# Peaks of the up and gate products taken by VectorE straight from PSUM in pairs, six row sums of h on ScalarE, and the gate tiles one step sooner

## The chip, the cores and the metric

The kernel runs on the 8 NeuronCores of one Trainium2 chip. All cores run the same program, each on 16 of the 128 sequences; no core waits for another. The metric is the device time in microseconds of the slowest core.

## The reference

```
def step(prev_h, xw_t): return tanh(xw_t + prev_h @ Wh)      # 32 steps, 128 sequences, width 128
xw = x @ Wx + b
x = act_qdq(hs)                                # one scale from the peak of |hs| over everything
up = act_qdq(x @ lpbq_dequant(w_up).T)         # 128 -> 384
gate = act_qdq(x @ lpbq_dequant(w_gate).T)
sig = fixed_qdq_u16(sigmoid(gate))
gate = act_qdq(gate * sig)
o = act_qdq(gate * up)
return x_in + o @ lpbq_dequant(w_down).T
```

`act_qdq` rounds to 16 bits with a scale from the largest magnitude of the whole tensor. So before `up` and `gate` can be rounded, the largest magnitude of both products over all 4096 tokens has to be known.

## The kernel before

Every core computes two recurrences. The exact one covers its own 16 sequences and the first 11 of 32 steps (`EXACT`); it reproduces the order of rounding of the reference and is long. The plain one covers all 128 sequences and is needed for the peaks only. The rest of the exact states and the whole of the output come in a second block (`feed_forward`), which starts on all engines together once all have ended the first.

One exact step t (0 to 10) goes like this. TensorE spreads the state into quarters (L481), VectorE multiplies them with a mask into `h_diag` (L261, two halves), TensorE makes four grid products for h (L380 to L387), ScalarE copies them (L517), VectorE runs two prefix scans for h (L747), TensorE adds the low products (L394), ScalarE copies these (L524) and negates the prefixes (L537, `negate`). VectorE then sums 16 rows of 383 links in two reductions (L757, `fold_h`). The same is done for x one step ahead, except that its rows are summed by ScalarE, one instruction and one read of its accumulator per row (L550, `fold_x`): four of them beside the grid copies of h, twelve behind the negations and the first two x grid copies. VectorE adds the bias (L761) when all 16 rows of x are summed, and ends the step with a chain of some 40 small instructions (`tanh`), the last of which split the new state (L741). Two x scans (L747) open and follow: the first stands ahead of `h_diag`, the second behind it.

Beside this chain each step does side work. Steps 0 to 2 do the plain recurrence; in step 3 the weights are turned and the states scaled; in step 4 VectorE takes a rounding bias off the tokens (`unbias_tokens`, L904, four instructions behind the h scans). Steps 4 to 7 compute 48 tiles of 128x512, up and gate, twelve a step: TensorE multiplies into one of two side banks (L440), ScalarE copies the magnitude to SBUF (L583), and in the next step VectorE takes the peak over six tiles at a time (L914, `tile_peak`, two of 3072 elements behind the h scans). In step 8 (`PEAK_STEP`) the peaks are joined, shared over the partitions by GpSimd (`share`, L356) and made into scales (`scale_products`). Steps 8 to 10 (`GATE_STEPS`) recompute the 24 gate tiles (L448) and round them (L591), 8, 10 and 6. Behind step 10 ScalarE does eight early sigmoids and magnitudes (`early_sigmoid`, L615, L619) behind a table load.

The engines' queues are in the order of the code. Side tiles are put into numbered slots of a step (`side_work`); the slots behind `GRID_SLOT + 1` lie between the x products at the end of the step.

Of the kernel before, what the change touches and what calls it, by code (L numbers as in the profile page):

```python
# [55 lines left out]
def exact_and_plain(nc, inp, shared):  # L56
# [5 lines left out]
    with ExitStack() as ctx:  # L62
# [18 lines left out]
        TILES_PER_STEP = 12  # L81
        TILES = 2 * M * NCH
        GATES = M * NCH
        TILE_STEPS = -(-TILES // TILES_PER_STEP)
# [9 lines left out]
        def step_tiles(t):  # L94

            if not 0 <= t - FIRST_TILE_STEP < TILE_STEPS:
                return 0
            return min(TILES_PER_STEP, TILES - TILES_PER_STEP * (t - FIRST_TILE_STEP))

        def tile_of(t, i):  # L100

            half = step_tiles(t) // 2
            q = TILES_PER_STEP // 2 * (t - FIRST_TILE_STEP) + i % half
            return i // half, q // NCH, q % NCH

        def tiles_before(t):
            return TILES_PER_STEP * (t - FIRST_TILE_STEP)

# [10 lines left out]
        def gates_in_slot(t, slot):  # L119

            step = GATE_STEPS.index(t)
            if step == 0:

                parts = [range(0), *(range(k, k + 1) for k in range(2)), range(2, 6), range(6, 7), range(7, NCH)]
                return parts[max(0, slot - SLOTS_PER_STEP + len(parts))]
            first = (NCH, NCH + SLOTS_PER_STEP - 1, GATES)
            return [first[step - 1] + n for n in in_slot(slot, first[step] - first[step - 1])]
# [12 lines left out]
        side = [psum(f"side{i}", [P, CH]) for i in range(SIDE_BANKS)]  # L140


        y_stage = gate[:, :].bitcast(F32).rearrange("p (i n) -> p i n", n=CH)
        stage = y_stage[:, :, :].rearrange("p i n -> p (i n)")
# [12 lines left out]
        y_amax = sb("y_amax", [P, 2, TILE_STEPS])  # L157
# [61 lines left out]
        x_rows_summed, xw_ready = sem("x_rows_summed"), sem("xw_ready")  # L219
        tail_op = sem("tail_op")  # L220
# [5 lines left out]
        y_ready, y_copied, y_peaked = sem("y_ready"), sem("y_copied"), sem("y_peaked")  # L226
# [55 lines left out]
        HALVES = ((0, 1), (2, 3))  # L282

# [34 lines left out]
        def _(pool):  # L318
# [42 lines left out]
            for t in range(EXACT):  # L361
                negate(X, t, 0)
                pool.wait_ge(prefix_ready[H], PARTS * (t + 1))
# [7 lines left out]
                if t == PEAK_STEP:  # L371
                    share(UP, 2, 2)

        @block.tensor
        def _(pe):
# [55 lines left out]
            def tile(t, i):  # L431
                j, m, c = tile_of(t, i)
                n = tiles_before(t) + i
                if n == 0:
                    pe.wait_ge(w_copied, 3)
                    pe.wait_ge(tokens_ready, TOKEN_PARTS)
                if n >= SIDE_BANKS:

                    pe.wait_ge(y_copied, n - SIDE_BANKS + 1)
                nc.tensor.matmul(side[n % SIDE_BANKS][:, :], wT[:, j, m, :], token_chunk(c),  # L440
                                 start=True, stop=True).then_inc(y_ready, 1)

            def gate_tile(n):
                if n < SIDE_BANKS:
                    pe.wait_ge(y_copied, TILES)
                else:
                    pe.wait_ge(gate_copied, n - SIDE_BANKS + 1)
                nc.tensor.matmul(side[n % SIDE_BANKS][:, :], wT[:, 1, n // NCH, :], token_chunk(n % NCH),  # L448
                                 start=True, stop=True).then_inc(gate_y, 1)

            def side_work(t, slot):
# [9 lines left out]
                else:  # L461
                    for i in in_slot(slot, step_tiles(t)):
                        tile(t, i)
# [11 lines left out]
            for t in range(EXACT):  # L475
# [11 lines left out]
                side_work(t, 0)  # L487
                for g in range(G):
# [812 lines left out]
```

## Time and profile before

| | us |
|---|---|
| median of 3 runs (499.62 to 500.5) | 499.91 |
| the profiled execution | 498.76 |
| its span on the slowest core | 497.0 |
| spans of the 8 cores | 491.8 to 497.0 |
| granted TensorE clock, mean, by core | 0.786 to 0.813 |
| VectorE busy | 432.9 (87%) |
| ScalarE busy | 383.5 (77%) |
| TensorE matmul busy | 324.4 (65%) |
| GpSimd busy | 83.2 (17%) |

The profile shows one execution on the slowest core, core 6. PE is TensorE's matmul queue, PEld its weight loads, DVE is VectorE, ACT ScalarE, POOL GpSimd. An instruction's duration reaches to its last write; the next of the same engine can start a little sooner. PEclk is the granted clock of TensorE as a share of 2.4 GHz.

### The profile page before, as it was taken

The numbers are of one execution on the slowest core, as the hardware profiler recorded it, in microseconds if no ns is written. First come the engines' busy times: TensorE is split into PE (matmuls) and PEld (weight loads), VectorE is DVE, ScalarE is ACT, GpSimd is POOL, SyncE is SP. The second block draws the span as 40 slices with busy tenths as digits, with TensorE's granted clock in tenths as the row PEclk, the third lists the DMA queues.
The fourth block names the chain that finished last, engine by engine and source line by source line (L and its number), as shares of the span: only waits on it lengthen the run. The fifth ranks groups of instructions, "written<-read, shape, count | busy, mean of one in ns | idle before, by whom it ended". The sixth has DMA issues, their size and how long they took to land. (4 is left out here: it accounts for less than half of the span.)

```text
span 497.0 us, 4568 instructions; the slowest of 8 cores (491.8 to 497.0 us)
## 1 busy us (share of the span) xinstructions
PE 324.4 (65%) x1417; PEld 234.6 (47%) x1417; DVE 432.9 (87%) x652; ACT 383.5 (77%) x771; POOL 83.2 (17%) x57
## 2 busy tenths in 40 slices
PE   0284686684775494983974975866876914689933
PEld 0273575574664372561552552554553701356413
DVE  0999479889998999999899899899997786697996
ACT  1096849869769869898898998898698997674860
POOL 0417014014011314022031130140110110000000
PEclk9996579688777565996996995985887976576966
DMA  8200000000000000000000000000000000000000
GB/s 230 95 1 1 1 0 1 0 1 1 1 1 0 0 1 1 1 0 0 2 1 0 1 1 1 1 0 0 1 1 1 1 0 0 22 0 0 1 0 22
DMA packets 2041, 4.86 MB, mean 10 GB/s; under 512 B 480, under 2 KB 1120, under 8 KB 1888
## 3 DMA queue, kind: packets, MB, share of 16 engines
q1 hardware_dynamic: 2016, 4.56, 3.2%
q8 instruction: 11, 0.18, 0.1%
q14 instruction: 14, 0.11, 0.1%
HBM read 4.30 MB, written 0.26 MB: 9 GB/s over the span
## 5 line engine op out<-in xcount | busy, mean ns | idle before, releaser
L550 ACT ACTIVATE x_links<-x_links 128x383 f32<-128x383 f32 x176 | 90.0, 537 | 0.0
L351 POOL TENSOR_SCALAR x_links<-x_links 128x1016 f32<-128x1016 f32 x22 | 35.3, 1607 | 289.4 <-DVE x_links L747 196.7
L757 DVE TENSOR_REDUCE h_sums<-h_links 128x8 f32<-128x3064 f32 x22 | 72.5, 3334 | 1.5 <-ACT h_links L537 1.4
L440 PE MATMUL side<-hs_all,wT 128*128 128x512 f32 x96 | 54.6, 691 | 28.2 <-ACT gate L583 21.5
L394 PE MATMUL x_prod<-x_diag,st_hh 128*128 128x256 f32 x88 | 40.8, 463 | 20.1 <-ACT x_grid_part L517 20.1
L747 DVE TENSOR_TENSOR_SCAN x_links<-keep,x_grid_part 128x1024 f32<-128x1024 f32 x22 | 50.3, 2285 | 0.0
L380 PE MATMUL x_prod<-ones,bias_in 128*128 128x512 f32 x44 | 26.4, 601 | 36.2 <-DVE st_hl L706 21.4
L747 DVE TENSOR_TENSOR_SCAN h_links<-keep,h_grid_part 128x1024 f32<-128x1024 f32 x22 | 48.9, 2267 | 0.0
L517 ACT ACTIVATE x_grid_part<-x_prod 128x512 f32<-128x512 f32 x44 | 25.4, 609 | 28.4 <-PE x_prod L387 28.4
L524 ACT COPY x_links<-x_prod 128x512 f32<-128x512 f32 x44 | 37.5, 863 | 8.9 <-PE x_prod L394 8.2
L530 ACT ACTIVATE x_links<-x_links 128x512 int8<-128x512 uint8 x22 | 42.7, 1941 | 0.7
L261 POOL TENSOR_TENSOR x_diag<-mask,x_piece 128x2048 fp32r<-128x2048 f32 x10 | 39.1, 3915 | 6.8 <-issue 6.8
L583 ACT ACTIVATE gate<-side,scale 128x512 f32<-128x512 f32 x48 | 33.0, 706 | 9.3 <-PE side L440 8.9
L448 PE MATMUL side<-hs_all,wT 128*128 128x512 f32 x48 | 28.5, 720 | 17.1 <-ACT gate L591 17.1
L440 PEld LDWEIGHTS side<-hs_all,wT 128*128 128x128 f32 x96 | 19.1, 218 | 43.2 <-ACT gate L583 27.6
L550 ACT ACTIVATION_READ_ACCUMULATOR x_links<-x_links 128x1 f32 x176 | 37.9, 215 | 0.0
L517 ACT ACTIVATE h_grid_part<-h_prod 128x512 f32<-128x512 f32 x44 | 25.6, 597 | 15.7 <-PE h_prod L387 15.6
L261 DVE TENSOR_TENSOR h_diag<-mask,h_prod 128x1024 fp32r<-128x1024 f32 x22 | 25.8, 1214 | 12.6 <-PE h_prod L481 12.6
L394 PEld LDWEIGHTS x_prod<-x_diag,st_hh 128*128 128x128 f32 x88 | 21.3, 242 | 30.7 <-ACT x_grid_part L517 24.8
L415 PE MATMUL side<-hs_all,wx 128*128 128x128 f32 x64 | 17.6, 365 | 27.9 <-ACT hs_all L561 27.8
L537 ACT ACTIVATE h_links<-h_links 128x1016 f32<-128x1016 f32 x22 | 35.5, 1615 | 0.0
L524 ACT COPY h_links<-h_prod 128x512 f32<-128x512 f32 x44 | 34.3, 871 | 0.0
(189 smaller groups left out, 951.8 us busy)
## 6 DMA issues: line engine op xcount, KB each, us to landing
hs_all<-in_xT_all SPq DMA_DIRECT2D x1, 2048.0 KB, 11.1
gate<-in_w_ffn SPq DMA_DIRECT2D x1, 576.0 KB, 12.2
gate<-in_x_rep SPq DMA_DIRECT2D x1, 352.0 KB, 3.7
gate<-in_wx_rep SPq DMA_DIRECT2D x1, 256.0 KB, 3.5
gate<-in_wh_rep SPq DMA_DIRECT2D x1, 256.0 KB, 5.4
xT_own<-in_xT_own SPq DMA_DIRECT2D x1, 256.0 KB, 12.3
x_own<-in_x_own SPq DMA_DIRECT2D x1, 256.0 KB, 3.3
out<-x_own SPq DMA_DIRECT2D x2, 128.0 KB, 1.9
```

The source lines that it names most:

```text
L261: return engine.tensor_tensor(diagonal(c, u)[:, :, rows, :], mask[:, :].unsqueeze(1).unsqueeze(1).broadcast_to(shape), quarters.unsqueeze( ...
L351: nc.gpsimd.tensor_scalar(minus_slots(c)[:, rows, 0:P - 1], prefix_slots(c)[:, rows, 0:P - 1], -1.0, 1.0, ALU.mult, ALU.mult).then_inc(neg ...
L394: last = nc.tensor.matmul(out[:, s], st[c][:, g, :], diagonals(c, u, g, b), start=False, stop=(st is st_ll), skip_group_check=True)
L440: nc.tensor.matmul(side[n % SIDE_BANKS][:, :], wT[:, j, m, :], token_chunk(c), start=True, stop=True).then_inc(y_ready, 1)
L517: nc.scalar.mul(bank_slots(grid_part[c], g), groups(bank), -1.0).then_inc(grid_copied[c], 1)
L524: nc.scalar.copy(bank_slots(low_slots(c), g), groups(bank)).then_inc(low_copied[c], 1)
L530: nc.scalar.activation(x_last_bytes(I8)[:, rows, late_links], x_last_bytes(U8)[:, rows, late_links], ACT.Copy, scale=-128.0).then_inc(x_ma ...
L537: nc.scalar.mul(minus_slots(c)[:, rows, 0:P - 1], prefix_slots(c)[:, rows, 0:P - 1], -1.0) \
L550: nc.scalar.activation(row, row, ACT.Copy, accum_out=sums[X][:, n:n + 1]).then_inc(x_rows_summed, 1)
L583: nc.scalar.activation(y_stage[:, i, :], side[n % SIDE_BANKS][:, :], ACT.Abs, scale=scale[:, HS:HS + 1]) \
L747: v.tensor_tensor_scan(links[c][:, rows, :].rearrange("p n (k a) -> p (n k) a", a=3)[:, :, 1], keep[:, :, :].rearrange("p n k -> p (n k)") ...
L757: return v.tensor_reduce(sums[H][:, rows], links[H][:, rows, 0:CHAIN - 1], AX.X, ALU.add)
```

## The change

There are four parts.

- The tiles are now taken in pairs, which fill both side banks (one PSUM tensor of 128x1024). VectorE reads the pair from PSUM and takes the peak of its magnitudes in one reduction (`pair_peak`). ScalarE's copies, the staging in SBUF and `tile_peak` are gone.
- 24 pairs lie in three steps (4, 5, 6), eight in each, at named places in TensorE's and VectorE's queues. TensorE waits before each pair until the one before it has been reduced. The peak of the last pair of a step stands behind the first x scan of the next.
- In these steps ScalarE sums six of the 16 rows of h (`fold_h` on ScalarE, behind its second negation and ahead of the x grid copies); VectorE's second reduction has two rows left.
- The peaks are joined in step 7, ahead of `h_diag` (`product_peaks`, two small operations more than before), GpSimd's `share` stands ahead of its second x negation there, and the gate tiles lie in steps 7, 8 and 9, eight in each; step 10 has none. The token correction in step 4 stands ahead of `h_diag` instead of behind the h scans.

```diff
-        TILES_PER_STEP = 12
-        TILE_STEPS = -(-TILES // TILES_PER_STEP)
+        PAIRS = M * NCH
+        PAIRS_PER_STEP = 8
+        TILE_STEPS = PAIRS // PAIRS_PER_STEP
...
+        PLACES = range(PAIRS_PER_STEP)
+        BEFORE_GRID, AFTER_FIRST, AFTER_PREFIX, AMID_FOLD, AFTER_FOLD, IN_TANH, LATE_TANH, AT_END = PLACES
...
-            first = (NCH, NCH + SLOTS_PER_STEP - 1, GATES)
-            return [first[step - 1] + n for n in in_slot(slot, first[step] - first[step - 1])]
+            return [NCH * GATE_STEPS.index(t) + n for n in in_slot(slot, NCH)]
...
+        def h_rows_on_scalar(t):
+            return 6 if 0 <= t - FIRST_TILE_STEP < TILE_STEPS else 0
...
             for t in range(EXACT):
                 negate(X, t, 0)
+                if t == PEAK_STEP:
+                    share(UP, 2, 2)
                 pool.wait_ge(prefix_ready[H], PARTS * (t + 1))
                 negate(X, t, 1)
...
+            def pair(t, place):
+                q = pair_at(t, place)
+                if q is None:
+                    return
+                if q == 0:
+                    pe.wait_ge(w_copied, 3)
+                    pe.wait_ge(tokens_ready, TOKEN_PARTS)
+                else:
+                    pe.wait_ge(y_peaked, q)
+                j, ms, cs = pair_of(q)
+                for bank, m, c in zip(side, ms, cs):
+                    nc.tensor.matmul(bank, wT[:, j, m, :], token_chunk(c), start=True, stop=True).then_inc(y_ready, 1)
...
                 side_work(t, 0)
+                pair(t, BEFORE_GRID)
                 for g in range(G):
...
                 for g in range(G):
                     low_products(H, h_prod[:, g, :], g, t)
+                pair(t, AFTER_FIRST)
                 if more_x:
                     for g in HALVES[0]:
                         x_grid(t + 1, g)
+                pair(t, AFTER_PREFIX)
+                pair(t, AMID_FOLD)
...
                             (x_low if part else x_grid)(t + 1, g)
+                    if half is HALVES[0]:
+                        pair(t, AFTER_FOLD)
+                        pair(t, IN_TANH)
+                    elif not part:
+                        pair(t, LATE_TANH)
                 for slot in range(slot + 1, SLOTS_PER_STEP):
                     side_work(t, slot)
+                pair(t, AT_END)
...
+            def fold_h(u):
+                rows = h_rows_on_scalar(u)
+                if rows:
+                    act.wait_ge(low_copied[H], G * (u + 1))
+                    act.wait_ge(negated[H], PARTS * (u + 1))
+                for n in range(OWN - rows, OWN):
+                    row = links[H][:, n, 0:CHAIN - 1]
+                    nc.scalar.activation(row, row, ACT.Copy, accum_out=sums[H][:, n:n + 1]).then_inc(h_rows_summed, 1)
...
                     negate(H, t, i)
+                fold_h(t)
                 if more_x:
                     for g in HALVES[0]:
                         x_grid(t + 1, g)
...
                 rows = row_parts(PARTS)[i]
+                if i:
+                    rows = slice(rows.start, OWN - h_rows_on_scalar(u))
...
+            def pair_peak(t, place):
+                q = pair_at(t, place)
+                if q is None:
+                    return
+                dve.wait_ge(y_ready, 2 * (q + 1))
+                v.tensor_reduce(y_amax[:, q // (PAIRS // 2), q % (PAIRS // 2)].unsqueeze(1),
+                                side_pair[:, :, :].rearrange("p i n -> p (i n)"), AX.X, ALU.max,
+                                apply_absolute_value=True).then_inc(y_peaked, 1)
+            def product_peaks():
+                dve.wait_ge(y_peaked, PAIRS)
+                v.tensor_reduce(y_max[:, :], y_amax[:, :, :], AX.X, ALU.max).then_inc(y_joined, 1)
+                dve.wait_ge(y_joined, 1)
+                v.tensor_scalar(peak[:, UP:GATE + 1], y_max[:, :], scale[:, HS:HS + 1], None, ALU.mult) \
+                    .then_inc(peak_ready, 1)
...
             for t in range(EXACT):
                 prefix_sums(X, t, 0)
+                if t == FIRST_TILE_STEP:
+                    unbias_tokens(range(TOKEN_PARTS))
+                pair_peak(t - 1, AT_END)
+                if t == PEAK_STEP:
+                    product_peaks()
                 dve.wait_ge(quarters_ready, t + 1)
                 spread(v, H, t, h_quarters[:, :, first_rows], first_rows).then_inc(h_diag_ready, 1)
                 spread(v, H, t, h_quarters[:, :, late_rows], late_rows).then_inc(h_late_diag_ready, 1)
                 prefix_sums(X, t, 1)
-                for i in range(PARTS):
-                    prefix_sums(H, t, i)
+                pair_peak(t, BEFORE_GRID)
+                prefix_sums(H, t, 0)
+                pair_peak(t, AFTER_FIRST)
+                prefix_sums(H, t, 1)
                 early_side(t)
                 late_side(t)
-                for i in range(PARTS):
+                if t == PEAK_STEP:
+                    scale_products()
+                for i, place in enumerate((AFTER_PREFIX, AMID_FOLD)):
+                    pair_peak(t, place)
                     folded = op(fold_h(t, i))
+                pair_peak(t, AFTER_FOLD)
...
                 after(folded)
+                if h_rows_on_scalar(t):
+                    dve.wait_ge(h_rows_summed, sum(h_rows_on_scalar(u) for u in range(t + 1)))
                 tanh(t)
```

Two more `pair_peak` calls stand inside `tanh`: `IN_TANH` ahead of the first scan of the guesses (L782), `LATE_TANH` ahead of the two reductions to `correction` (L812).

## Rows read from the trace of the kernel before

**Rows 1.** Windows of steps 4, 5 and 9: bounds, length, busy time of each engine (instructions), clock.
```profile
174.97:210.09 35.12, 27.39 (x105) 18.88 (x105) 34.67 (x53) 29.07 (x61) 7.58 (x3) 0.75 0.00 1
210.09:245.32 35.23, 25.06 (x111) 16.36 (x110) 34.13 (x51) 31.84 (x64) 6.78 (x3) 0.85 0.00 1
...
353.91:386.39 32.48, 22.66 (x93) 15.85 (x93) 27.67 (x50) 26.95 (x59) 3.19 (x2) 0.79 0.00 1
```

**Rows 2.** Timeline of ScalarE in step 5: start, duration, engine, line, operation.
```profile
215.00 1.09 ACT L517 ACTIVATE h_grid_part<-h_prod 128x512 f32<-128x512 f32 x2 [0.42 <-PE h_prod L387]
...
223.22 1.61 ACT L537 ACTIVATE h_links<-h_links 128x1016 f32<-128x1016 f32 x1
...
225.63 0.56 ACT L550 ACTIVATE x_links<-x_links 128x383 f32<-128x383 f32 x1
...
231.68 1.27 ACT L583 ACTIVATE gate<-side,scale 128x512 f32<-128x512 f32 x2
```

**Rows 3.** Timeline of VectorE in step 5.
```profile
212.95 2.35 DVE L261 TENSOR_TENSOR h_diag<-mask,h_prod 128x1024 fp32r<-128x1024 f32 x2 [0.66 <-PE h_prod L481]
...
217.42 4.45 DVE L747 TENSOR_TENSOR_SCAN h_links<-keep,h_grid_part 128x1024 f32<-128x1024 f32 x2
...
234.79 0.22 DVE L761 TENSOR_SCALAR xw<-x_sums,b_col 128x16 f32<-128x16 f32 x1
```

**Rows 4.** Timeline of all engines in step 10 and at the switch of blocks.
```profile
390.92 2.35 DVE L261 TENSOR_TENSOR h_diag<-mask,h_prod 128x1024 fp32r<-128x1024 f32 x2 [2.33 <-PE h_prod L481]
...
408.63 1.29 ACT L591 ACTIVATE gate<-side,y_scale 128x512 int16<-128x512 f32 x2
...
416.17 1.28 ACT L615 ACT_TABLE_LOAD   x1
...
418.65 0.18 DVE L849 TENSOR_TENSOR hs_own<-quot_sel,corr 128x16 f32<-128x16 f32 x1
...
426.93 0.15 DVE L1184 TENSOR_SCALAR scale_factor<-scale 128x1 f32<-128x1 f32 x1 [8.11 <-PEq L62]
```

**Rows 5.** Groups by line, whole kernel: busy, mean ns of one; last, durations of L904.
```profile
L757 DVE TENSOR_REDUCE h_sums<-h_links 128x8 f32<-128x3064 f32 x22 | 72.5, 3334 | 1.5 <-ACT h_links L537 1.4
...
L914 DVE TENSOR_REDUCE y_amax<-gate 128x1 f32<-128x3072 f32 x8 | 26.3, 3334 | 0.0
L261 DVE TENSOR_TENSOR h_diag<-mask,h_prod 128x1024 fp32r<-128x1024 f32 x22 | 25.8, 1214 | 12.6 <-PE h_prod L481 12.6
...
L261 DVE TENSOR_TENSOR x_diag<-mask,x_piece 128x1024 fp32r<-128x1024 f32 x2 | 2.4, 1222 | 0.0
...
L583 ACT ACTIVATE gate<-side,scale 128x512 f32<-128x512 f32 x48 | 33.0, 706 | 9.3 <-PE side L440 8.9
...
L904 DVE TENSOR_SCALAR hs_all<-hs_all x4: 669/1371/4117, 185.9 to 192.5; 128x1024 f32<-128x1024 f32 x4
```

**Rows 6.** Timeline of TensorE's matmuls in step 5.
```profile
214.22 0.51 PE L385 MATMUL h_prod<-h_diag,st_all 128*128 128x256 f32 x2 [0.51 <-DVE h_diag L261]
...
216.63 0.28 PE L394 MATMUL h_prod<-h_diag,st_hh 128*128 128x256 f32 x1
...
219.47 0.39 PE L380 MATMUL x_prod<-ones,bias_in 128*128 128x512 f32 x1
...
220.86 1.88 PE L440 MATMUL side<-hs_all,wT 128*128 128x512 f32 x4
...
232.42 3.78 PE L440 MATMUL side<-hs_all,wT 128*128 128x512 f32 x4 [6.10 <-ACT gate L583]
```

**Rows 7.** Windows at the start of step 9, TensorE alone: length, busy, granted clock.
```profile
357.00:360.00 3.00, 2.71 (x9) 0.50 0.02 5
360.00:363.00 3.00, 3.00 (x14) 0.52 0.00 0
```

**Rows 8.** Waits, whole kernel: us in total, times, longest.
```profile
POOL peak_all L356 <- issue: 12.1, 2, 6.3
```

More of the change, by code:

```diff
@@ L92, in exact_and_plain, with pair_of, pair_at @@
             (PLAIN_PER_STEP * t + half_step, PLAIN_PER_STEP * (t + 1)))]
[L94 to L107, printed above, removed]
+        def pair_of(q):
+            j, n = q // (PAIRS // 2), 2 * q % (M * NCH)
+            return j, [(n + i) // NCH for i in range(2)], [(n + i) % NCH for i in range(2)]
+        def pair_at(t, place):
+            step = t - FIRST_TILE_STEP
+            return PAIRS_PER_STEP * step + place if 0 <= step < TILE_STEPS else None
+        PLACES = range(PAIRS_PER_STEP)
+        BEFORE_GRID, AFTER_FIRST, AFTER_PREFIX, AMID_FOLD, AFTER_FOLD, IN_TANH, LATE_TANH, AT_END = PLACES
         TILE_SLOTS = range(GRID_SLOT + 2, SLOTS_PER_STEP - 1)
@@ L139, in exact_and_plain @@
         h_quarters = h_prod[:, G - 1, :].rearrange("p (g n) -> p g n", g=G)
-        side = [psum(f"side{i}", [P, CH]) for i in range(SIDE_BANKS)]
-        y_stage = gate[:, :].bitcast(F32).rearrange("p (i n) -> p i n", n=CH)
-        stage = y_stage[:, :, :].rearrange("p i n -> p (i n)")
+        side_pair = psum("side", [P, SIDE_BANKS, CH])
+        side = [side_pair[:, i, :] for i in range(SIDE_BANKS)]
+        stage = gate[:, :].bitcast(F32)
         w_rep = [stage[:, c * CH:(c + 1) * CH].rearrange("p (g h) -> p g h", g=G) for c in (X, H)]
@@ L370, in _ @@
                     x_diagonal(t + 2)
-                if t == PEAK_STEP:
-                    share(UP, 2, 2)
         @block.tensor
@@ L573, in bias_tokens @@
                                          bias=round_bias[:, 0:1]).then_inc(tokens_biased, 1)
-            def tile(t, i):
-                half = step_tiles(t) // 2
-                if t > FIRST_TILE_STEP and i % half == 0:
-                    act.wait_ge(y_peaked, 2 * (t - 1 - FIRST_TILE_STEP) + i // half + 1)
-                n = tiles_before(t) + i
-                act.wait_ge(y_ready, n + 1)
-                nc.scalar.activation(y_stage[:, i, :], side[n % SIDE_BANKS][:, :], ACT.Abs, scale=scale[:, HS:HS + 1]) \
-                    .then_inc(y_copied, 1)
             def gate_tile(n):
@@ L605, in side_work @@
                         gate_tile(n)
-                else:
-                    for i in in_slot(slot, step_tiles(t)):
-                        tile(t, i)
             def early_sigmoid(n):
@@ L931, in early_side @@
                         state_peak(2 * t - 1)
-                elif t == FIRST_TILE_STEP:
-                    unbias_tokens(range(TOKEN_PARTS))
-                elif step_tiles(t - 1):
-                    tile_peak(t - 1, 0)
             def late_side(t):
```

41 lines of the change are left out of this document (8 added, 33 removed).

## The prediction

> **What bounds the kernel now.** I read the page's busy shares first, then one window per step of the exact recurrence, then each engine's timeline inside a step. The step windows show VectorE busy for 34.1 of the 35.2 us of step 5 and ScalarE for 31.8, while step 9, which has no tile peaks, takes 32.5 us with VectorE busy for 27.7 [rows 1]. So steps 5 to 8 are bound by VectorE, with ScalarE only some 3 us behind it: in step 5 ScalarE finishes the row sums of x at 231.68 [rows 2], and VectorE, which needs them for the bias, arrives at 234.79 without waiting [rows 3]. In steps 9 and 10 it is the other way round. ScalarE's rows end last there, and in step 10 ScalarE then still has six gates, a table load and eight early sigmoids to do. The next block starts for all engines only at 426.93, 8.1 us after VectorE's last work (418.83), because ScalarE is still at its sigmoids [rows 4].
>
> I count from the start of a step's window, which is the end of h_split. Steps 4 to 10 and the switch to the next block take 426.93 - 174.97 = 251.96 us before. Steps 0 to 3 and the block behind the switch are not edited and keep their time.
>
> **The price of the new operations.** One pair peak reduces 1024 PSUM elements. No such row exists. The bounds are 1.11 us (1024/3064 of the 3334 ns of a row reduction, from SBUF) and 1.21 us (the 1024-element h_diag, which reads PSUM) [rows 5]. I take 1.2, since it is the nearest in size and source, and 1.12 us of queue for it, as neighbours overlap by 0.08 us (two H scans are 4.45 us, not 4.54 [rows 3]). Per tile step VectorE loses two reductions of 3072 (6.5 us) and six of eight rows in the second h reduction (3.33 to 0.9 us), and gains eight peaks (9.0 us): 8.9 less, 9.0 more, and one tile step fewer. ScalarE loses 12 copies of 706 ns a step and gains six rows at (231.68 - 225.63)/12 = 0.504 us, 3.0 us [rows 2, 5].
>
> That PSUM costs VectorE nothing extra is what h_diag (from PSUM, 1214 ns) and x_diag (from SBUF, 1222 ns) show [rows 5]. The Trainium skill (VectorE: DVE Perf Modes, the section on the TRN2 errata) charges a fixed 120 cycles for a PSUM source against 58 for SBUF. By that rule a peak would cost about 65 ns more, an estimate from the page's figures, and the 24 of them 1.6 us. The two rows speak against it, so the sum goes by the rows.
>
> **Where they lie.** A pair now uses both side banks. TensorE can't compute the next pair before VectorE has read the last, and VectorE can't read before TensorE is done. A pair takes TensorE 1.88 us at the full clock and 3.78 us at the half clock [rows 6]. Two places lie on the path that ends the step.
>
> The first is the pair ahead of the h grid. It waits for the peak of the pair before it, which VectorE takes behind its first X scan, so it starts at about 3.4. TensorE has then had only the small quarter products and biases to do since the last pair of the step before. In step 9 TensorE began the same way after an idle end of step, and its clock was at the half level (1.2 GHz) from 357 to past 360, where busy work brought it back to the full one (2.4 GHz) [rows 7]. I therefore take 3.78 us here: the pair ends at 7.2, and the four grid products, 2.4 us at the full clock [rows 6], end at about 10.1 instead of 6.5. ScalarE's first grid copy starts at 8.0 instead of 4.9 (215.00 in step 5 [rows 2]).
>
> The second is the pair behind the low products. Those take 219.47 - 216.63 = 2.84 us [rows 6], so they end at 12.9, and the pair at 14.8. VectorE has been through the first H scan at 11.6 and now waits, because the peak of this pair stands in its queue ahead of the second H scan. Peak to 16.0, second H scan (2.27) to 18.2. Before, the two scans ended at 221.87, which is 11.8 [rows 3]. Behind that scan are queued ScalarE's second negation (at 13.1 before, free at once), its six new h rows, two x grid copies, and the twelve rows of x. From the start of the negation to the end of the rows it is 231.68 - 223.22 = 8.46 us [rows 2], now with 3.03 more: 18.2 + 8.46 + 3.03 = 29.7. VectorE's own queue (two peaks, reductions of 3.25 and 0.85) is through at 24.5; then it waits for a pair that TensorE can start only behind the first low x products, which need ScalarE's x copies (23.7), so that the peak ends at about 27.6. Still it must wait 2 us for ScalarE's rows to add the bias. The tail from there to the next step took 245.32 - 234.79 = 10.53 us [rows 1, 3] and holds two peaks more (2.24), whose pairs are ready. Step 5 and step 6: 29.7 + 10.5 + 2.2 = 42.4 us each.
>
> Step 4 has no peak left over from the step before, but the four token corrections now stand ahead of h_diag. Before they took 7.3 us beside GpSimd's x_diag, one of them 4117 ns, while the shortest took 669 ns [rows 5]. Early in the step only a 1.6 us negation runs beside them. I take 2.7 us (bounds 2.4, four of the shortest, and 4.3). The tokens are ready at 4.9, so the first pair starts 1.5 later than in step 5: 43.9 us.
>
> Step 7: a last pair peak and the joining of the peaks (two tiny operations with their waits, 0.5) stand ahead of h_diag, 1.6 us more than step 9's 32.5 [rows 1]: 34.1. The shared maximum on GpSimd stands behind its first negation and ahead of the second. It took up to 6.3 us of issue [rows 8], so it ends at about 10.8, ahead of the end of the H scans at 12.7 for which both the second negation and VectorE's scaling wait. It is hidden; without that cover, what it is late by would come on top. Steps 8 and 9 have eight gates each. I take 32.2, step 9's length less 0.3, as the clock should be up at their start. Step 10 has no gates. Its h_diag waited 2.33 us for the quarters because of the ten gates in step 9; with eight I take 1.7 of that off, so the rows end at 22.24 - 1.7 = 20.5, and the table load follows at once. From table load to the next block it was 426.93 - 416.17 = 10.76 us [rows 4]. That is 31.3 where 426.93 - 386.39 = 40.5 stood: 9.2 us gained. No DMA is moved and SyncE's queue is the same.
>
> **Sum.** 43.9 + 2 x 42.4 + 34.1 + 2 x 32.2 + 31.3 = 258.5 us against 251.96: 6.5 us more. The profiled execution took 498.76 us (span 497.0), so 505.3 on its scale. The median of the runs, 499.91, lies 1.15 above it, and the forecast for it is 506.4. Break-even for the three tile steps is (251.96 - 129.8)/3 = 40.7 us each. That is the number on which the sign hangs.
>
> **Rivals.**
> - The clock stays at the full level at the start of the tile steps (for it: the pair at 220.86 [rows 6]; against it: the start of step 9 [rows 7]). Then the first pair ends at 5.3, the second at 12.3, the scan at 15.7, the rows at 27.4, and a step takes 40.1, step 4 41.6. With 0.7 less in steps 8 to 10 (a first copy 0.2 us earlier in each) that makes 250.9, 1 us less than before: 498.8.
> - Faster: the pairs are ready when VectorE comes to them. It decides at the pair behind the low products: if it is ready by the end of the first H scan (11.1), the second scan ends at 14.4 and the step at 38.8, step 4 at 41. With the other steps as above that makes 248.4, or 3.5 less: 496.4. For it speaks that VectorE's own work, 34.1 - 6.5 - 2.4 + 9.0 = 34.2 us, fits in less than a step of before; against it that the low products alone reach to 10.4 at the best clock.
> - Slower still: the clock falls again in the middle of the step, while ScalarE sums h rows, as it did ahead of 232.42, where a pair took 3.78 [rows 6]. Then the pair behind the low x products comes 1.9 late and the one inside tanh too, some 1.4 to 2.5 a step: 511 to 513.
> - The change doesn't do what it says at the end: the next block waits for something other than ScalarE's sigmoids, and the 8 us don't come. Against it: VectorE and TensorE idle there until the moment ScalarE ends. 514.
>
> **Numbers.** Forecast 0.55 (own range 502.5 to 509.5), full clock 0.13, faster 0.12, slower still 0.17, no gain at the end 0.03. The range 498.8 to 512 leaves out most of the faster case, the last, and the tip of the slow one. A change of 0.2%, about 1 us, is what a measurement can tell from none: faster 0.17, within 0.09, slower 0.74.
>
> **What would show it.** In the profile after, VectorE's wait for the pair's products ahead of the second H scan (2 to 4 us in each of steps 4 to 6); xw waiting for ScalarE's x rows in those steps; tile steps of 42 to 44 us; pairs of 3.8 us at their start at a granted clock of 0.5; step 10 with the next block some 31 us behind its start. I would be wrong if TensorE kept its clock, if the pair peak cost much more or less than 1.2 us, or if the six h rows found idle time of ScalarE that I have put on the path.

## The result, and the profile after

The changed kernel takes 505.62 us (median of 4 runs) against 500.0 of the kernel before. One of the four (515.48) had a die at a lower clock and is left out of the ratio, which is 1.010 with a 95% interval of 1.0077 to 1.0122. So the change makes the kernel slower, by 1.0% or about 5 us; the forecast was 506.4.

These are the windows of steps 4 to 9, and of step 10 up to the switch of blocks, on the slowest core (core 5, span 502.9 of 504.69 us). The columns are those of [rows 1].

```profile
176.54:221.43 44.89, 32.42 (x120) 19.25 (x120) 37.16 (x60) 28.71 (x65) 7.04 (x3) 0.84 0.00 1
221.43:263.78 42.35, 32.48 (x120) 19.74 (x120) 34.53 (x57) 27.97 (x64) 6.75 (x3) 0.89 0.00 1
263.78:306.40 42.62, 31.15 (x120) 18.30 (x120) 34.56 (x57) 28.11 (x64) 6.69 (x3) 0.88 0.00 1
306.40:340.60 34.20, 24.67 (x103) 18.28 (x104) 29.75 (x55) 26.30 (x57) 7.59 (x4) 0.75 0.00 1
340.60:372.00 31.40, 21.83 (x100) 15.03 (x98) 27.59 (x49) 28.84 (x60) 6.77 (x3) 0.84 0.00 0
372.00:403.90 31.90, 22.66 (x110) 16.19 (x109) 27.73 (x50) 29.97 (x62) 3.18 (x2) 0.84 0.00 1
403.90:434.66 30.76, 8.16 (x53) 6.62 (x52) 27.25 (x47) 29.80 (x63) 3.19 (x2) 0.69 0.00 1
```

VectorE is busy in step 5 for about as long as before (34.53 us against 34.13 in [rows 1]), but the step is 7.1 us longer. The difference is waits. Its timeline in step 5 shows where; in brackets stands the idle time before an instruction and who ended it.

```profile
223.55 1.20 DVE L919 TENSOR_REDUCE y_amax<-side 128x1 f32<-128x1024 f32 x1
224.66 2.34 DVE L255 TENSOR_TENSOR h_diag<-mask,h_prod 128x1024 fp32r<-128x1024 f32 x2
...
230.24 2.28 DVE L749 TENSOR_TENSOR_SCAN h_links<-keep,h_grid_part 128x1024 f32<-128x1024 f32 x1
234.91 1.22 DVE L919 TENSOR_REDUCE y_amax<-side 128x1 f32<-128x1024 f32 x1 [2.39 <-PE side L439]
236.06 2.28 DVE L749 TENSOR_TENSOR_SCAN h_links<-keep,h_grid_part 128x1024 f32<-128x1024 f32 x1
...
248.84 1.22 DVE L919 TENSOR_REDUCE y_amax<-side 128x1 f32<-128x1024 f32 x1 [4.14 <-PE side L439]
250.27 0.23 DVE L765 TENSOR_SCALAR xw<-x_sums,b_col 128x16 f32<-128x16 f32 x1 [0.21 <-ACT x_links L555]
...
252.20 1.23 DVE L919 TENSOR_REDUCE y_amax<-side 128x1 f32<-128x1024 f32 x1 [0.62 <-PE side L439]
...
278.22 1.22 DVE L919 TENSOR_REDUCE y_amax<-side 128x1 f32<-128x1024 f32 x1 [2.80 <-PE side L439]
...
293.57 0.23 DVE L765 TENSOR_SCALAR xw<-x_sums,b_col 128x16 f32<-128x16 f32 x1 [1.86 <-ACT x_links L555]
```

The last two lines are from step 6: the same wait ahead of the second h scan, and the bias, which there waits 1.86 us for ScalarE's rows of x.

The second h scan (236.06) stands behind a wait of 2.39 us for the pair behind the low products. It ends 16.9 us into the step; both scans were through at 11.8 in [rows 3]. ScalarE's second negation waits for it:

```profile
228.73 1.09 ACT L522 ACTIVATE h_grid_part<-h_prod 128x512 f32<-128x512 f32 x2 [11.36 <-PE h_prod L384]
...
238.37 1.61 ACT L542 ACTIVATE h_links<-h_links 128x1016 f32<-128x1016 f32 x1 [1.31 <-DVE h_links L749]
240.07 0.52 ACT L565 ACTIVATE h_links<-h_links 128x383 f32<-128x383 f32 x1
...
250.03 0.20 ACT L555 ACTIVATION_READ_ACCUMULATOR x_links<-x_links 128x1 f32 x1
```

The first grid copy comes at 7.3 us (4.9 in [rows 2]), the negation at 16.9 (13.1), the last row of x ends at 28.8 (21.6). TensorE's matmuls of pairs, and its clock at the start of the same step (columns of the second view: length, busy, granted clock):

```profile
224.80 3.42 PE L439 MATMUL side<-hs_all,wT 128*128 128x512 f32 x4
...
233.00 1.88 PE L439 MATMUL side<-hs_all,wT 128*128 128x512 f32 x4
...
245.63 3.17 PE L439 MATMUL side<-hs_all,wT 128*128 128x512 f32 x4
```

```profile
220.00:223.00 3.00, 1.52 (x7) 0.50 0.00 0
223.00:226.00 3.00, 3.00 (x7) 0.50 0.00 0
226.00:229.00 3.00, 3.00 (x11) 0.71 0.00 0
229.00:232.00 3.00, 3.00 (x24) 1.00 0.00 0
```

The pair ahead of the grid took 3.42 us at the half clock, the one behind the low products 1.88 at the full one, and the one at 245.63 3.17, because the clock had fallen again (0.63 in the window from 244 to 247).

What was gained at the end is also there. ScalarE's table load starts right behind the rows, and the next block 0.8 us after the last work of VectorE instead of 8.11 as in [rows 4]:

```profile
423.90 1.28 ACT L616 ACT_TABLE_LOAD   x1
...
434.66 0.15 DVE L1200 TENSOR_SCALAR scale_factor<-scale 128x1 f32<-128x1 f32 x1 [0.80 <-PEq L62]
```

### The profile page after: what moved, and what is told of

It reads as the page before. It is cut to its first block and busy times, and to the rows that moved or that the text cites. A ratio compares the mean times of both kernels' runs of the same rounds, so it can differ in the third digit from the quotient of the medians.

```text
span 502.9 us, 4576 instructions; the slowest of 8 cores (499.9 to 502.9 us)
## 1 busy us (share of the span) xinstructions
PE 321.4 (64%) x1417; PEld 232.4 (46%) x1417; DVE 424.7 (84%) x669; ACT 361.0 (72%) x759; POOL 82.7 (16%) x57
## 5 line engine op out<-in xcount | busy, mean ns | idle before, releaser
L348 POOL TENSOR_SCALAR x_links<-x_links 128x1016 f32<-128x1016 f32 x22 | 35.1, 1597 | 305.9 <-DVE x_links L749 197.1
L761 DVE TENSOR_REDUCE h_sums<-h_links 128x8 f32<-128x3064 f32 (+1 forms) x22 | 65.6, 3009 | 1.4 <-ACT h_links L542 1.3
L391 PE MATMUL x_prod<-x_diag,st_hh 128*128 128x256 f32 x88 | 37.6, 428 | 20.3 <-ACT x_grid_part L522 20.3
L529 ACT COPY x_links<-x_prod 128x512 f32<-128x512 f32 x44 | 36.9, 861 | 13.5 <-PE x_prod L391 12.9
L919 DVE TENSOR_REDUCE y_amax<-side 128x1 f32<-128x1024 f32 x24 | 29.1, 1212 | 17.8 <-PE side L439 17.7
L446 PE MATMUL side<-hs_all,wT 128*128 128x512 f32 x48 | 28.8, 695 | 18.6 <-ACT gate L595 18.6
L555 ACT ACTIVATION_READ_ACCUMULATOR x_links<-x_links 128x1 f32 x176 | 37.7, 214 | 0.0
L439 PEld LDWEIGHTS side<-hs_all,wT 128*128 128x128 f32 x96 | 18.4, 212 | 40.7 <-DVE y_amax L919 23.6
L412 PE MATMUL side<-hs_all,wx 128*128 128x128 f32 x64 | 17.7, 368 | 28.3 <-ACT hs_all L576 28.3
## 6 DMA issues: line engine op xcount, KB each, us to landing
gate<-in_w_ffn SPq DMA_DIRECT2D x1, 576.0 KB, 12.8
```

The lines of the kernel that those rows point to most:

```text
L348: nc.gpsimd.tensor_scalar(minus_slots(c)[:, rows, 0:P - 1], prefix_slots(c)[:, rows, 0:P - 1], -1.0, 1.0, ALU.mult, ALU.mult).then_inc(neg ...
L391: last = nc.tensor.matmul(out[:, s], st[c][:, g, :], diagonals(c, u, g, b), start=False, stop=(st is st_ll), skip_group_check=True)
L439: nc.tensor.matmul(bank, wT[:, j, m, :], token_chunk(c), start=True, stop=True).then_inc(y_ready, 1)
L529: nc.scalar.copy(bank_slots(low_slots(c), g), groups(bank)).then_inc(low_copied[c], 1)
L555: nc.scalar.activation(row, row, ACT.Copy, accum_out=sums[X][:, n:n + 1]).then_inc(x_rows_summed, 1)
L761: return v.tensor_reduce(sums[H][:, rows], links[H][:, rows, 0:CHAIN - 1], AX.X, ALU.add)
```

## The experiments

Ten kernels were timed in rounds against the kernel before, whose median was 499.6 to 500.5 us there, and one ran once. A whole run depends on more than the steps in question. The time ahead of step 4 differed by up to 4.8 us between the cores of one run, and the second block took 67.0 to 71.0 us on cores that do the same work. So beside the time I give the steps' lengths, from the end of one split of the state to the next, and "4 to switch", from the start of step 4 to the next block. On the slowest core that was 252.0 before and 258.1 after.

| kernel | us | ratio to before (95%) | steps 4, 5, 6 | 4 to switch |
|---|---|---|---|---|
| before | 500.0 | | 35.1, 35.2, 36.0 (and 36.2 for 7) | 252.0 |
| changed | 505.62 | 1.0077 to 1.0122 | 44.9, 42.4, 42.6 | 258.1 |
| rows of h on VectorE | 503.22 | 1.0032 to 1.0073 | 45.1, 42.2, 42.3 | 258.1 |
| peak behind the scan | 501.44 | 0.9999 to 1.0044 | 43.3, 40.9, 40.9 | 253.7 |
| clock filled, core 0 | 503.83 | 1.0047 to 1.0094 | 43.6, 40.9, 40.9 | 254.0 |
| clock filled, core 6 (slowest) | | | 45.8, 42.0, 42.4 | 258.0 |
| gates late | 516.77 | 1.0277 to 1.0355 | 45.1, 42.5, 42.6 | 267.9 |
| first pair early, core 3 (slowest) | 504.99 | 1.0050 to 1.0103 | 46.8, 43.8, 41.5 | 260.5 |
| first pair early, core 6 | | | 46.2, 40.8, 40.8 | 255.9 |
| both moves | 498.89 | 0.9946 to 0.9998 | 44.7, 40.0, 39.1 | 252.4 |
| and three rows, tokens first | 496.98 | 0.9902 to 0.9961 | 41.5, 40.1, 39.1 | 248.9 |
| and folds first | 501.92 | 1.0018 to 1.0050 | 42.9, 41.8, 40.8 | 254.0 |
| and folds first, clock filled | 499.75 | 0.9964 to 1.0017 | 43.0, 40.6, 40.6 | 252.2 |
| single tiles, on the 496.98 one | 491.8 | 0.9798 to 0.9892 | 40.3, 37.7, 39.1 | 245.4 |
| single tiles alone, one run | 503.58 | | 44.6, 41.2, 41.2 | 255.4 |

Unless a core is named, the steps are those of the slowest one.

### The six rows of h back on VectorE

```diff
         def h_rows_on_scalar(t):
-            return 6 if 0 <= t - FIRST_TILE_STEP < TILE_STEPS else 0
+            return 0 if 0 <= t - FIRST_TILE_STEP < TILE_STEPS else 0
```

> The changed kernel with all 16 rows of h summed by VectorE again. If ScalarE's chain (second negation, six h rows, x copies, twelve x rows) sets the end of the tile steps, it ends 3.0 us sooner, at 25.8 into step 5, and VectorE's own queue, 2.4 us longer, becomes the later one at about 26.9: 1.9 us less in each of three steps, 499.9 us. If VectorE's own work sets the step, the two h reductions come back on the path: 2.4 us more a step, 512.8 us.

Neither came out. The steps kept their lengths. VectorE did reach the bias as early as forecast, 26.7 us into step 5 and without waiting for ScalarE, but then stood before the pair inside tanh (VectorE, then TensorE, same step of this kernel):

```profile
246.64 1.22 DVE L919 TENSOR_REDUCE y_amax<-side 128x1 f32<-128x1024 f32 x1
247.77 0.23 DVE L765 TENSOR_SCALAR xw<-x_sums,b_col 128x16 f32<-128x16 f32 x1
...
251.66 1.23 DVE L919 TENSOR_REDUCE y_amax<-side 128x1 f32<-128x1024 f32 x1 [2.59 <-PE side L439]
```

```profile
247.91 3.65 PE L439 MATMUL side<-hs_all,wT 128*128 128x512 f32 x4 [2.40 <-DVE y_amax L919]
```

TensorE can begin that pair only once the peak just ahead of the bias is taken. VectorE asks for it 1.3 us behind the bias, and TensorE needed 3.65 us for it, mostly at the half clock (in step 6 the pair took 2.71 and the wait was 1.64). What ScalarE had given, the handover took back. But the fallen clock is a large part of it: at the full clock a pair takes 1.98 us, so 1.7 of the 2.59 us and 0.7 of the 1.64 go to the clock, and 0.9 us is left for the handover itself, by this estimate. So ScalarE's chain is not the only thing that ends the step; the chain of pairs is right behind it. This run alone doesn't show that at the full clock; the kernel with three rows below does. The run's median is 2.4 us below the changed kernel's, although nothing changed between step 4 and the switch (258.1 both times). The difference lies outside these steps, for instance in a second block of 67.1 us on the slowest core against 68.2.

### The peak behind the second scan

```diff
-                pair_peak(t, AFTER_FIRST)
                 prefix_sums(H, t, 1)
+                pair_peak(t, AFTER_FIRST)
```

> The changed kernel with one swap in VectorE's queue: the peak of the pair behind the low products is taken behind the second h scan, no longer ahead of it. If the wait for that pair delays ScalarE's second negation, the negation starts when ScalarE's copies end (15.5 into step 5 instead of 16.9), the rows end 1.5 us sooner, 1.5 us less a step: 501.1 us. VectorE then waits some 2 us for the next pair, in its slack. If the pair's wait doesn't reach the step's end, no change: 505.6 us. If the waits between pairs set the step, it gets longer by up to 2 us a step: 511 us.

Steps of 43.3, 40.9 and 40.9 us, 1.5 to 1.7 less each, and 501.44 us: the first case. (The slowest core, core 0, took 71.0 us for the second block, the others 67.3 to 70.1, so the run gained less than the steps.) VectorE's timeline in step 5 of this kernel has both scans in one piece, ending 13.5 us into the step, and a wait of 2.08 us for the next pair, which costs nothing, since ScalarE's rows still end last:

```profile
227.99 4.48 DVE L749 TENSOR_TENSOR_SCAN h_links<-keep,h_grid_part 128x1024 f32<-128x1024 f32 x2 [0.17 <-ACT h_grid_part L522]
...
236.37 1.23 DVE L919 TENSOR_REDUCE y_amax<-side 128x1 f32<-128x1024 f32 x1 [2.08 <-PE side L439]
...
246.97 0.23 DVE L765 TENSOR_SCALAR xw<-x_sums,b_col 128x16 f32<-128x16 f32 x1 [1.70 <-ACT x_links L555]
```

### The clock filled

```diff
+                if t + 1 in range(FIRST_TILE_STEP, PEAK_STEP + 1):
+                    pe.wait_ge(low_copied[H], G * (t + 1))
+                    for _ in range(8):
+                        nc.tensor.matmul(h_prod[:, 0, :], bias_in[:, :], ones[:, :], start=True, stop=True)
                 pair(t, AT_END)
+                if t + 1 in range(FIRST_TILE_STEP, PEAK_STEP + 1):
+                    for _ in range(10):
+                        nc.tensor.matmul(h_prod[:, 0, :], bias_in[:, :], ones[:, :], start=True, stop=True)
```

> The changed kernel with 8 and 10 matmuls of no use (512 columns each, into an h bank that is free then) on both sides of the last pair of steps 3 to 6. If the half clock at the start of the tile steps is what makes the first pair 3.4 us and the first grid copy late, then the pair takes 1.9, the first copy comes 1.3 us sooner, and each tile step and step 7 are 0.5 to 1.3 us shorter: 500.5 to 503.5 us. If the handover between the engines alone sets it, no change: 505.6 us, or up to 1 us more where the fillers are in the way of the quarters.

The filling worked on some cores and not on others, which makes a comparison inside one run. Granted clock at the start of step 5, first core 0, then core 6:

```profile
218.00:221.00 3.00, 1.86 (x11) 1.00 0.00 0
221.00:224.00 3.00, 2.65 (x10) 1.00 0.00 0
```

```profile
221.00:224.00 3.00, 1.86 (x11) 1.00 0.00 0
224.00:227.00 3.00, 2.57 (x5) 0.65 0.00 0
227.00:230.00 3.00, 3.00 (x14) 0.78 0.00 0
```

And the first pair of step 5, on the same two cores:

```profile
221.35 1.98 PE L439 MATMUL side<-hs_all,wT 128*128 128x512 f32 x4 [1.46 <-DVE y_amax L926]
```

```profile
224.43 3.36 PE L439 MATMUL side<-hs_all,wT 128*128 128x512 f32 x4 [1.46 <-DVE y_amax L926]
```

Core 0 kept the full clock and took 40.9 us for steps 5 and 6, as did cores 2, 3 and 5. On core 6 it fell to 0.65 just when the first pair came, and it took 42.0 and 42.4. So the clock is worth 1.1 to 1.5 us a step, where 0.5 to 1.3 was forecast, but the slowest core, which is what is measured, was one that lost it: 503.83 us, just outside the forecast of 500.5 to 503.5. Nor does a core that keeps the clock keep all of its gain: core 2 had the full clock too and reached the switch in 253.9 us, but its second block took 71.0 us against 68.3 on core 6, so its span is only 0.8 us shorter.

### The gates as late as before

```diff
-        GATE_STEPS = (PEAK_STEP, PEAK_STEP + 1, PEAK_STEP + 2)
+        GATE_STEPS = (PEAK_STEP + 1, PEAK_STEP + 2, PEAK_STEP + 3)
```

> The changed kernel with the gate tiles in steps 8, 9 and 10, eight in each, as late as before. If the early end is worth what ScalarE's gates, table load and sigmoids took behind step 10, the switch comes about 40.5 us behind the start of step 10 instead of 30.8, and step 7 and 8 change by less than 1 us: 514 to 516 us. If the next block waits for something else, 505.6 us.

516.77 us, a little above the forecast (the slowest core's second block took 70.9 us). The switch comes 39.7 us behind the start of step 10 instead of 30.8, behind a table load at 432.30, with VectorE idle for 9.78 us:

```profile
432.30 1.28 ACT L616 ACT_TABLE_LOAD   x1
...
443.06 0.15 DVE L1200 TENSOR_SCALAR scale_factor<-scale 128x1 f32<-128x1 f32 x1 [9.78 <-PEq L62]
```

The early end is worth 8.9 us in step 10. From step 4 to the switch it is 267.9 - 258.1 = 9.8 us.

### The first pair early, and both moves

Near the end of `tanh`, ahead of L839, VectorE takes the peak of the step's last pair; TensorE computes the next step's first pair ahead of the quarters (not in step 4):

```diff
                 prefix_sums(X, t, 0)
...
-                pair_peak(t - 1, AT_END)
...
                 op(v.tensor_tensor(quot_sel[:, :], quot_sel[:, :], small_z[:, :], ALU.add))
                 after(n)
+                pair_peak(t, AT_END)
...
+                if t != FIRST_TILE_STEP:
+                    pair(t, BEFORE_GRID)
                 pe.wait_ge(h_split_ready, t + 1)
...
                 side_work(t, 0)
-                pair(t, BEFORE_GRID)
+                if t == FIRST_TILE_STEP:
+                    pair(t, BEFORE_GRID)
```

> The changed kernel with two moves: the peak of a step's last pair is taken near the end of tanh instead of behind the next step's first x scan, and TensorE computes the next step's first pair ahead of the quarters instead of ahead of the h grid (steps 5 and 6; step 4 keeps its place, as its tokens come late). If that first pair is one of the two waits that make a tile step long, h_diag starts at 2.1 instead of 3.2, ScalarE's first grid copy at about 4.5 instead of 7.3, the rows of x end at 27.0 instead of 28.8, and steps 5 and 6 take 40.8 instead of 42.4, step 4 1.1 more, step 7 1.1 less: 502.3 us. If only the pair behind the low products counts, all that is before it is slack: 505.6 us or a little more.

Six of the eight cores took 46.0 to 46.2, 40.7 to 40.8 and 40.8 to 40.9 us, as forecast for steps 5 and 6. Core 3, the slowest, had 43.8 in step 5 and core 7 41.8. So the place ahead of the grid is one of the two waits, worth 1.6 us in steps 5 and 6. Step 4 pays 1.2 for the third peak in its tail, as forecast, and step 7 is not shorter (34.0 to 34.2), where I had forecast 1.1 less. Of the run's time little is left: 504.99, where 502.3 was forecast. The pair now stands ahead of the quarters, and when it runs at the half clock they are late; h_diag waited 0.89 us for them in step 5 of core 6 and 1.26 of core 3. Core 3 also waited 4.09 us for the pair ahead of the bias, where core 6 waited 2.48.

The second kernel has this and the swap of the peak and the second scan:

> Both waits gone: the moves of the kernel with the first pair early, and the peak of the pair behind the low products taken behind the second h scan. If these two are the whole reason why the tile steps are long, the second negation starts at 13.0, the rows end at 24.5, steps 5 and 6 take 38.3 us, step 4 44.5 and step 7 33.1: 495.9 us, below the kernel before. If the chain of pairs itself (at least 1.2 for the peak and 1.9 for the products, eight times) takes over, steps of 40 us: 499 to 500 us.

498.89 us, steps of 44.7, 40.0 and 39.1. The waits were the larger part, but not the whole: the second case. VectorE in step 5 still waits once for the quarters and twice in the chain of pairs (and 0.85 us at the bias for ScalarE's rows):

```profile
222.82 2.35 DVE L255 TENSOR_TENSOR h_diag<-mask,h_prod 128x1024 fp32r<-128x1024 f32 x2 [0.70 <-PE h_prod L478]
...
236.07 1.22 DVE L923 TENSOR_REDUCE y_amax<-side 128x1 f32<-128x1024 f32 x1 [2.08 <-PE side L439]
...
243.75 1.23 DVE L923 TENSOR_REDUCE y_amax<-side 128x1 f32<-128x1024 f32 x1 [1.22 <-PE side L439]
```

### Three rows, and the tokens ahead of the scan

```diff
-            return 6 if 0 <= t - FIRST_TILE_STEP < TILE_STEPS else 0
+            return 3 if 0 <= t - FIRST_TILE_STEP < TILE_STEPS else 0
...
-                prefix_sums(X, t, 0)
                 if t == FIRST_TILE_STEP:
                     unbias_tokens(range(TOKEN_PARTS))
+                prefix_sums(X, t, 0)
```

> The kernel without the two waits, and also three instead of six h rows on ScalarE and the token corrections of step 4 ahead of its first x scan. Step 4 should take 2 to 2.5 us less, as TensorE can have its first pair under that scan. The three rows end ScalarE's chain 1.5 us sooner and lengthen VectorE's by 1.3, and the chain of pairs inside tanh gives most of it back, so 0 to 0.5 us a step: 493 to 494 us. If it is ScalarE's chain alone that ends the step, 1.5 us a step: 490 us.

496.98 us. Step 4 fell from 44.7 to 41.5. Steps 5 and 6 stayed (40.1 and 39.1), so here too it is the chain of pairs that gives back what ScalarE's shorter chain offers: in step 5 the bias comes at 25.1 us instead of 25.9 and waits for no row, but the pair inside tanh, which had been ready, is now waited for 0.93 us, with TensorE at 1.98 us a pair. The 3 us missing against the forecast are the miss of the kernel before it: both forecasts were made together, and this one starts from 495.9 us, where 498.89 was measured. Two of the eight cores, 0 and 5, took 41.0 us for steps 5 and 6. Their first pair ran at the half clock (3.78 us), and h_diag waited 1.84 us for the quarters behind it.

### The reductions ahead of the peaks, without and with filling

```diff
                 for i, place in enumerate((AFTER_PREFIX, AMID_FOLD)):
-                    pair_peak(t, place)
                     folded = op(fold_h(t, i))
+                    pair_peak(t, place)
```

> The kernel of the last call (first pair early, peak behind the scan, three h rows, tokens first) with VectorE's two h reductions ahead of the peaks of the third and fourth pair instead of behind them. VectorE's wait of 2.1 us for the third pair is covered by the first reduction. If the chain of pairs were the only bound nothing would be gained; by the rows, the bias is then added when ScalarE's rows end (24.5 into the step instead of 25.1), and the pair inside tanh is waited for some 1 us as before: 0.5 to 0.7 us less in each of three steps, 495.3 us. If the steps are bound by the chain of pairs: 497 us.

> The same with 8 matmuls of no use on both sides of the last pair of steps 3 to 6. If the half clock at the start of a step still costs (the first pair takes 2.8 us instead of 2.0 there and the quarters stand behind it, so that h_diag waits 0.9), the steps of those cores whose clock stays up take 1 to 1.5 us less: 492 to 494 us. If the fillers only stand in the way of the first pair and the quarters: 496 to 498 us.

The first missed on the wrong side: 501.92 us. The wait for the third pair is gone, and the same 2.08 us stand before the fifth (core 3, step 5):

```profile
238.26 1.23 DVE L923 TENSOR_REDUCE y_amax<-side 128x1 f32<-128x1024 f32 x1
241.56 1.23 DVE L923 TENSOR_REDUCE y_amax<-side 128x1 f32<-128x1024 f32 x1 [2.08 <-PE side L439]
```

From 238.26 to 241.56 is 3.30 us: 1.23 of the peak and 2.08 of waiting, about the least distance from one peak to the next at the full clock. Where the chain runs without a break here, the order of the other work doesn't matter. That explains why nothing was gained. The steps were also 1.5, 0.9 and 2.0 us longer on core 3 than on core 3 of the kernel it was made from, and there TensorE's clock is in play. The third peak now comes later, so TensorE idles 2.40 us ahead of the fourth pair instead of 1.32, on all cores and in all three steps. In step 4 this pair then ran mostly at the half clock on all eight cores (3.0 to 3.7 us; here core 3, and below it core 3 of the other kernel):

```profile
193.68 3.35 PE L439 MATMUL side<-hs_all,wT 128*128 128x512 f32 x4 [2.40 <-DVE y_amax L923]
```

```profile
194.40 1.98 PE L439 MATMUL side<-hs_all,wT 128*128 128x512 f32 x4 [1.32 <-DVE y_amax L923]
```

In steps 5 and 6 five cores had the same. The other three, core 3 among them, lost the clock at the end of the step instead, and h_diag waited 1.84 us for the quarters. That part is not from the order: core 0 of the other kernel had the same 1.84 us in step 5 and took 41.03 us, against 41.02 on core 3 here. So the new order gained nothing in the chain and gave TensorE a longer idle time, behind which its clock was down. No run tests whether the idle time alone does that. Filling the clock gave 499.75, within 0.2% of the kernel before. It missed both of its forecasts, which start from the 495.3 us that the first did not reach. From step 4 to the switch it took 1.8 us less than without filling on the slowest cores, and 0.7 less by the median of the eight.

### Single tiles

```diff
-                dve.wait_ge(y_ready, 2 * (q + 1))
-                v.tensor_reduce(y_amax[:, q // (PAIRS // 2), q % (PAIRS // 2)].unsqueeze(1),
-                                side_pair[:, :, :].rearrange("p i n -> p (i n)"), AX.X, ALU.max,
-                                apply_absolute_value=True).then_inc(y_peaked, 1)
+                for i in range(2):
+                    n = 2 * q + i
+                    dve.wait_ge(y_ready, n + 1)
+                    v.tensor_reduce(y_amax[:, n // PAIRS, n % PAIRS].unsqueeze(1), side_pair[:, i, :],
+                                    AX.X, ALU.max, apply_absolute_value=True).then_inc(y_peaked, 1)
...
-                else:
-                    pe.wait_ge(y_peaked, q)
...
-                for bank, m, c in zip(side, ms, cs):
+                for i, (bank, m, c) in enumerate(zip(side, ms, cs)):
+                    if q:
+                        pe.wait_ge(y_peaked, 2 * q - 1 + i)
```

> The kernel with the first pair early, the peak behind the scan, three h rows and the tokens first, with one more edit: at every place VectorE takes the two tiles of a pair in two reductions of 512, and TensorE may overwrite each bank as soon as its own tile is reduced. Over VectorE's work it costs up to 0.1 us a pair, 0.8 a step. If the handover of both banks at once is what paces the steps (3.3 us from one peak to the next), the pace becomes about 2.7 us and a step loses 1 to 2 us of waits against 0.8 of work: 494 to 496.5 us. If the pace is set by VectorE's work, 0.8 us more a step: 499.4 us.

> The changed kernel with that edit alone. The wait behind the low products ends 0.5 us sooner, as only the second tile's 0.65 us lie behind the products and not 1.2, so the second h scan ends 0.5 us sooner and so do ScalarE's rows: 0.4 to 0.6 us less in steps 4 to 6 each, 504 us by one look. If the two banks at once don't matter, steps of 42.4 us as before.

491.8 us, 1.55% less than the kernel before (ratio 0.9798 to 0.9892) and better than forecast. VectorE's timeline in step 5 and the cost of one reduction (last line, from the groups by line):

```profile
227.78 1.26 DVE L925 TENSOR_REDUCE y_amax<-side 128x1 f32<-128x512 f32 x2
229.66 0.69 DVE L925 TENSOR_REDUCE y_amax<-side 128x1 f32<-128x512 f32 x1 [0.62 <-PE side L439]
230.52 0.69 DVE L925 TENSOR_REDUCE y_amax<-side 128x1 f32<-128x512 f32 x1 [0.17 <-PE side L439]
```

```profile
L925 DVE TENSOR_REDUCE y_amax<-side 128x1 f32<-128x512 f32 x48 | 31.0, 681 | 2.5 <-PE side L439 2.4
```

The wait of 2.08 us has become 0.62 and 0.17, and two reductions are 1.26 us together where one took 1.20. All waits of these reductions for TensorE are 2.4 us in the whole run; in the kernel it was made from they are 9.0, in the changed kernel 17.7. Step 6 of this core stayed at 39.1 us, because h_diag waited 1.25 us for the quarters. Alone on the changed kernel the edit takes 1.2 and 1.4 us off steps 5 and 6, over twice what I expected. In step 5 it shortens the wait ahead of the second h scan from 2.39 us to 1.42 and 0.17, and the one for the pair behind the low x products from 4.14 to 1.50 and 0.17; the wait inside tanh is gone:

```profile
233.76 0.69 DVE L921 TENSOR_REDUCE y_amax<-side 128x1 f32<-128x512 f32 x1 [1.42 <-PE side L439]
```

## Why the prediction came out, point by point

- **Price of a pair peak.** 1.2 us taken; 24 of them are 29.1 us, 1.212 each, the same as h_diag's 1.211. The lower bound of 1.11, scaled down from a long reduction, had left out the fixed part of an instruction. The changed kernel has reductions of two sizes from SBUF: 3.336 us for 3064 elements and 0.939 for 766. A straight line through them gives 1.21 us for 1024, an estimate, and the peak from PSUM takes the same:

```profile
L919 DVE TENSOR_REDUCE y_amax<-side 128x1 f32<-128x1024 f32 x24 | 29.1, 1212 | 17.8 <-PE side L439 17.7
...
L761 DVE TENSOR_REDUCE h_sums<-h_links 128x2 f32<-128x766 f32 x3 | 2.8, 939 | 0.0
```

  By the rule of the Trainium skill (VectorE: DVE Perf Modes, the TRN2 errata) the peak would take about 65 ns more than the same reduction from SBUF, an estimate from the page's figures. This trace doesn't agree.
- **The first pair.** Half clock and 3.78 us forecast; half clock and 3.42 measured. First grid copy 7.3 instead of 8.0: the clock rose while the pair was still at work.
- **The second pair.** VectorE's second h scan was forecast to end at 18.2 and ended at 16.9; the wait was 2.4 us instead of 3.2. The low products took 2.84 us as forecast (230.16 to 233.00), but they began at 8.7 us and not at 10.1. The pair had ended 0.4 us sooner, my 10.1 held 0.5 us more than its own terms (7.2 and 2.4 make 9.6), and the rest is that the grid products begin a little before the pair's last write.
- **Step 5 and 6.** 42.4 forecast each, 42.35 and 42.62 measured. Step 6 went as told: the rows end at 29.8 us (29.7 forecast), and the tail is 12.8 (12.7). In step 5 the sum is right by luck, because two misses cancel. ScalarE's rows ended 0.9 us sooner. The clock fell in the middle of step 5, as in the rival "slower still", so the pair in front of the bias was waited for 4.14 us and the one in tanh 0.62, and the tail took 13.5 us instead of 12.7.
- **That ScalarE's six rows set the end.** They do set it in step 6 (VectorE waits 1.86 us there), but the step of the argument which made them the cause was incomplete. Without them nothing was won in the steps, because the next pair was not ready. I had put the chain of pairs 2 us ahead of the rows and had not priced its continuation into tanh, where the sum calls the pairs ready: one pair must follow another there within 1.2 us of work. The runs showed 2.59 and 1.64 us of waiting without the six rows, of which, by the estimate above, 0.9 us is the handover at the full clock and the rest the fallen clock.
- **The rival with the full clock.** It had steps of 40.1 us. On the cores that kept the clock, steps 5 and 6 took 40.9, still above the break-even of 40.7, and core 0 took 254.0 us from step 4 to the switch, 252.0 before. So the clock alone doesn't make the change pay.
- **Step 4.** 43.9 forecast, 44.9 measured. The four token corrections took 3.8 us, not 2.7: one of them 2.04 us beside GpSimd's negation, so that my upper bound of 4.3 was the nearer one. This is the term that makes up the 1.0 us.
- **Steps 7 to 10.** 34.1, 32.2, 32.2 and 31.3 forecast; 34.2, 31.4, 31.9 and 30.8 measured. GpSimd's shared maximum cost nothing: it ended at 10.6 us, and neither VectorE's scaling nor ScalarE waited for it, although GpSimd's second negation began only 4.9 us behind the end of the h scans. The gain at the end, 9.2 us, measured 9.8 (40.5 to 30.8), and the kernel with late gates confirms its cause.
- **Untouched parts.** Steps 4 to the switch: 258.5 forecast, 258.1 measured. Ahead of it the slowest core came 1.6 us later than before, and behind it the second block took 68.2 us instead of 70.1. I had forecast no change for both. They nearly cancel, which is luck again.

The second block's 1.9 us need no edit to appear. On core 6 before, TensorE's clock there was at 0.55 of full from 440 to 453, and VectorE waited 2.52 us for ScalarE's magnitudes; after, the clock was at 0.87 in the same part of the block. But in the very run of the kernel before, three cores had no such wait and took 68.2 to 68.4 us, and the five that had it took 69.7 to 70.1. No run tests that the clock is what makes the wait.

## What to carry to other kernels

Where a consumer reads all of TensorE's free banks in one instruction, producer and consumer take turns, and each turn costs both their times: here at least 3.3 us from one peak to the next, with eight pairs in a step. Before such work is put into a serial chain, add up that chain by itself, beside the engines' sums. Splitting the read by bank cost VectorE 0.06 us a pair and took 1.2 and 1.4 us off steps 5 and 6 of the changed kernel. A wait placed ahead of an instruction that other engines depend on costs what is behind it, and swapping two lines was worth 1.5 us a step.

## What was not expected of the hardware

- In one run of one kernel, core 0 kept the full clock through the start of step 5 and core 6, with the same work in the same order (the small quarter products and biases, then the first pair), fell to 0.65. In a tile step that is over 1 us. The second block took 67.0 to 71.0 us on cores that do the same work; where it took 68.2 and 70.1, the clock differed as told above.
- A token correction of 1024 elements takes VectorE 667 ns alone and 2043 ns when it meets GpSimd's negation, which in turn takes 1.90 us instead of 1.6.
- The kernel with single tiles was the best at 491.8 us, and its VectorE does more work in more instructions than the one it beat.
